# Attention and a gated FFN on 8 cores: a new schedule, and score matmuls over 64 or 65 rows in place of 128

## The chip, the cores and the metric

The kernel runs on the 8 cores of one Trainium2 chip. Each core takes two of the sixteen batches and does the whole computation on them; nothing passes between cores. The metric is the device time of the slowest core in microseconds, and what is compared is the median of several runs. A profile is one execution, shown for one core; unless another is named, it is core 2, the slowest of that execution.

## The reference

```python
def _layernorm(x, axis=-1, eps=1e-05):
    m = jnp.mean(x, axis=axis, keepdims=True)
    v = jnp.var(x, axis=axis, keepdims=True)
    return (x - m) / jnp.sqrt(v + eps)

# x, ctx_1024: (16, 256, 256) f32; 16 heads of 16; window 64; hidden 768
def _L0_xattn_ref(q, k, v, W_proj, b_proj):
    qh, kh, vh = ...   # (batch, head, token, 16)
    scores = jnp.einsum('bhqd,bhkd->bhqk', qh, kh) * scale
    dist = jnp.abs(idx[None, :] - idx[:, None])
    scores = jnp.where(dist[None, None] > WINDOW, -jnp.inf, scores)
    attn = jax.nn.softmax(scores, axis=-1)
    y = jnp.einsum('bhqk,bhkd->bhqd', attn, vh)
    return y.transpose(0, 2, 1, 3).reshape(Bsz, Tlen, N_EMBD) @ W_proj.T + b_proj

def _L0_ffn_ref(x, w_gate, w_up, w_down):      # weights times 1/127
    h = jax.nn.silu(gate) * up
    return jnp.einsum('bsh,dh->bsd', h, wd)

x = x + _L0_xattn_ref(_layernorm(x), ctx_1024, ctx_1024, W_proj, b_proj)
x = x + _L0_ffn_ref(_layernorm(x), w_gate, w_up, w_down)
```

## The kernel before, in words

The code is written by hand for each engine: a block of instructions for SyncE (`sp`), GpSimd (`pool`), ScalarE (`act`), VectorE (`dve`) and TensorE (`pe`), in the order in which that engine carries them out. Semaphores tie them. There is no scheduler; the order in the source is the order on the chip, and a wait holds up all that stands behind it on its engine or queue. On-chip memory for matmul results (PSUM) has 8 banks, and a bank's reuse is a wait as well.

**The start.** X (the two batches' tokens) and the transposed context are loaded, X is normalised (`norm`, L434) and transposed by TensorE (`x_turn`, L601). A float32 value is split in two float16 parts, high and low (L326, L480 for Q; L318, L279 for K). Four slots of 16 rows of the tensors Q4 and K4 take these parts: Q high, high, low, low against K high, low, high, low, by DMAs that copy a part into a slot (L223, L277, L282). A contraction over these 64 rows is the float32 product of a head's 16 elements. Row 64 of K4 is a constant, row 64 of Q4 a shift: minus the maximum of the scores of each query. Rows 65 to 127 of Q4 are zeros, and those of K4 the constant, written by memsets (L272, L418): all score matmuls contract 128 rows. Matmuls of `ident` with itself (L775, "fills") stand where TensorE would otherwise have nothing to do; their results are not used.

**The loop.** The 32 pairs of batch and head go in 8 groups of 4, one for each step k of a loop. A step does the following on TensorE:
- `scores_inner(k)` (masks L648, scores L652 and L654) and `scores_outer(k)` (masks L628 and L630, scores L634 and L636): scores with the queries in the rows, for the maxima alone. The window's masks are added by matmuls of 64 rows from `ident_twice` and `masks`.
- `scoresT(k-2)` (L683): the scores again, with keys in the rows and the shift in row 64, two heads at a time in four PSUM banks. ScalarE takes the exponential of each (`exps`, L335), GpSimd zeroes what is out of the window (`mask`, L299, two heads at a time).
- `sum_heads` (L700): float32 matmuls of the probabilities with `vals`, the context with ones beside it, which give the weighted sums and their divisors at once. Sums of groups 0 and 1 both stand in step 4, and from there on `sum_heads(k-3)` stands at a step's end. ScalarE copies the result (`heads_copy`, L339).
- `neg_turn(k)` (L665, L666): transposes of the negated maxima that VectorE takes from both kinds of scores (L489 inner, L485 outer). ScalarE copies them (`neg_copy`, L330), and SyncE brings them into row 64 of Q4 (`shift`, L229). `scoresT(g)` waits for shift g.

**The tail.** Heads are turned (`heads_turn`, L713), divided by their sums, turned again (`y_turn`, L719) and projected (`project`, L728); X gets projection and bias (L511), is normalised a second time (L425, L430, and an inverse root by Newton steps of VectorE from L453 to L462, L434), turned (`x2_turn`, L601) and split (`xh`, L348; `xl`, L518). Then come 13 units of `gate_up` (L752), each with Silu (L355), a product (L527) and a split (`hh` L360 on ScalarE, `hl` L306 on GpSimd or VectorE), and as many of `down` (L767), five units behind. `out` is stored by SyncE (L248).

Of the kernel before, what the change touches and what calls it, by code (L numbers as in the profile page):

```python
# [15 lines left out]
P = 128  # L22
# [15 lines left out]

# [9 lines left out]

TWO_BANKS = (G - 3) * GROUP
# [14 lines left out]

GU_BANK = [(0, 1, 2)[n % 3] if n < HT else (0, 1, 2, 5, 6)[(n - HT) % 5] for n in range(NU)]
# [6 lines left out]
def build_program():  # L74
# [23 lines left out]
    with es:  # L98
        psum = es.enter_context(nc.psum_tensor("psum", [P, 8, 512], F32))


# [4 lines left out]
        eps = sb("eps", [P, 1], F32)  # L106
        rstd1 = sb("rstd1", [P, NT], F32)
        xn1 = sb("xn1", [P, NT, D], F32)
        st2 = sb("st2", [P, NT, 6], F32)
        mv2 = sb("mv2", [P, NT, 2], F32)  # L110
        rstd2 = sb("rstd2", [P, NT], F32)
        negvar2 = sb("negvar2", [P, NT], F32)
        newton = sb("newton", [P, NT], F32)
        newton3 = sb("newton3", [P, NT], F32)
# [11 lines left out]
        ident = sb("ident", [P, P], F32)  # L126
        ident_twice = sb("ident_twice", [BLK, 2, BLK], BF16)
        masks = sb("masks", [BLK, 2, BLK], BF16)
        neg = sb("neg", [P, G, 2, GROUP], F32)
# [24 lines left out]
        s_ones_v, s_ones_k, s_vals = sem("vals_ones"), sem("k_rows_filled"), sem("vals_ready")  # L154
        s_zero_q = sem("q_rows_zeroed")
        s_eps = sem("eps_ready")
# [5 lines left out]
        s_q4_last, s_k4_last = sem("q_last_slot_stacked0"), sem("k_last_slot_stacked1")  # L162
# [9 lines left out]
        s_st2, s_mv2, s_rs2, s_xn2 = sem("stats2"), sem("mv2"), sem("rstd2"), sem("normed2")  # L172
# [6 lines left out]
        bank_a, bank_av, bank_in, bank_out = psum[:, 0, :], psum[:, 5, :], psum[:, 6, :], psum[:, 7, :]  # L179

        bank_neg = bank_av[0:GROUP, T:2 * T]

        def slot_rows(dst, slot, b):
            return dst[slot * DH:(slot + 1) * DH, b].rearrange("d (h u) t -> d h (u t)", u=DT)

# [3 lines left out]
        def bank_b(r):  # L189
            return psum[:, 1 + r // 2, (r % 2) * 3 * BLK:(r % 2 + 1) * 3 * BLK]  # L190

        def bank_st(n):
            banks = (3, 4, 6, 7) if n < TWO_BANKS else (3, 4) if n < TWO_BANKS + GROUP else (3, 4, 1, 2)
            return psum[:, banks[n % len(banks)], :]

        def bank_tile(i):

            return psum[:, (7, 6, 3, 4)[i], :]  # L200


        def bank_x2(b, u):
            return (bank_in, (bank_out, bank_av)[b])[u]
# [4 lines left out]
        def bank_down(i):  # L209

            return (bank_out[:, 0:D], bank_out[:, D:2 * D], psum[:, 3, 0:D], psum[:, 4, 0:D])[i]

        with nc.Block() as block:

            @block.sync
            def _(sp):
                for b in range(B):
                    sp.dma_start(X[:, b * QT:(b + 1) * QT, :], x_in[:, b * QT:(b + 1) * QT, :]).then_inc(ld_x[b], 16)

                def stack(dst, parts, b, part, slots, ready, done):  # L220
                    sp.wait_ge(ready, b + 1)
                    for slot in slots:
                        sp.dma_start(slot_rows(dst, slot, b), parts[:, part, b].rearrange("p u t -> p (u t)")).then_inc(done, 16)  # L223


                def shift(g):
# [4 lines left out]
                stack(K4, kparts, 0, 0, (0, 2), s_kh, s_k4[0])  # L231
                stack(K4, kparts, 0, 1, (1, 3), s_kl, s_k4[0])
                stack(Q4, qparts, 0, 0, (0, 1), s_qh, s_q4[0])
                stack(Q4, qparts, 0, 1, (2,), s_ql, s_q4[0])
                sp.dma_start(ctxs[:], ctx_in).then_inc(ld_v, 16)
                stack(K4, kparts, 1, 0, (0, 2), s_kh, s_k4[1])
                stack(K4, kparts, 1, 1, (1,), s_kl, s_k4[1])
                stack(Q4, qparts, 1, 0, (0, 1), s_qh, s_q4[1])
                stack(Q4, qparts, 1, 1, (2, 3), s_ql, s_q4[1])
                shift(0)  # L240
                sp.dma_start(bias[:], bias_in.partition_broadcast(P)).then_inc(ld_bias, 16)
                shift(1)
# [9 lines left out]
            def _(pool):  # L252
# [49 lines left out]
                for g in range(G):  # L302
                    mask(g)
# [596 lines left out]
```

## Time and profile before

| | |
|---|---|
| median of 3 runs | 94.14 us (93.69 to 94.24) |
| profiled execution, span of core 2 | 92.2 us |
| the same execution, spans of the 8 cores | 86.8 to 92.2 us |
| TensorE busy on core 2 | 72.9 us, 79% of the span |
| VectorE, ScalarE, GpSimd busy | 47.6, 38.9, 35.1 us |

The span runs from the first to the last instruction of a core; the device time of a run has some time around it. The profiled execution has no time of its own but its span, so that a sum made against the span needs what lies between 92.2 and 94.14 added. Times in the rows are microseconds from the start of the core's span.

### The profile page before, as it was taken

To read this page: it belongs to the slowest core of one execution; us is meant where nothing else is said; L and a number is where in the kernel's file an instruction comes from. 1 tells how busy PE (TensorE), PEld (TensorE's weight loads), DVE (VectorE), ACT (ScalarE), POOL (GpSimd) and SP (SyncE) were. 2 spreads that over 40 slices of the span, in tenths; PEclk is the share of its full clock that TensorE was granted. 3 is DMA by queue.
4 is the path that set the end of the run, shared out by engine and by line. 5 is a ranking of instruction groups with operands and counts; after the bars stand their busy time and mean duration, and the time that the engine had idled before them with its cause. 6 is when DMAs were issued, how large, how long until landed. Compare 5 with 4: busy or idle time off the path is not lost.

```text
span 92.2 us, 2112 instructions; the slowest of 8 cores (86.8 to 92.2 us)
## 1 busy us (share of the span) xinstructions
PE 72.9 (79%) x648; PEld 50.4 (55%) x648; DVE 47.6 (52%) x119; ACT 38.9 (42%) x94; POOL 35.1 (38%) x90
## 2 busy tenths in 40 slices
PE   0780296359999299989999999988776987899970
PEld 0770296337364255454555477855635865688940
DVE  2407976406334214442284356379552898517980
ACT  1508127200103275352565746781454242646720
POOL 5906607231000077933538757696000053530000
PEclk9999759995555555555899999999999999999999
DMA  0781957999999997000000000000000000000303
GB/s 0 188 259 27 150 59 158 130 263 112 112 123 171 211 174 148 4 4 4 7 1 1 7 1 0 1 7 0 0 0 0 0 0 4 0 7 3 114 0 114
DMA packets 4202, 5.91 MB, mean 64 GB/s; under 512 B 512, under 2 KB 2976, under 8 KB 4192
## 3 DMA queue, kind: packets, MB, share of 16 engines
q1 hardware_dynamic: 3376, 3.82, 23.3%
q0 software_dynamic: 528, 1.44, 10.6%
q10 hardware_dynamic: 288, 0.52, 2.3%
q8 instruction: 5, 0.08, 0.4%
q14 instruction: 5, 0.04, 0.2%
HBM read 4.33 MB, written 0.52 MB: 53 GB/s over the span
## 4 chain that ended last, share of the span: by engine, by line
PE 48%; DMA 18%; DVE 16%; issue 9%; ACT 3%; POOL 1%; DVEq 1%; ACTq 0%; POOLq 0%; SPq 0%
PE psum L683 8%; DMA Q<-negT 7%; DMA X<-x 6%; PE psum L752 6%; DMA Q<-qparts 5%; PE psum L700 5%; PE psum L652 5%; PE psum L767 4%; PE psum L648 4%; DVE xn L434 4%; PE psum L634 3%; PE psum L728 2%; DVE X L511 2%; DVE newton L462 2%; PE psum L665 2%
## 5 line engine op out<-in xcount | busy, mean ns | idle before, releaser
L299 POOL TENSOR_SCALAR_AFFINE_SELECT probs<-probs 128x128 f32<-128x128 f32 (+1 forms) x64 | 20.5, 360 | 10.4 <-ACT probs L335 10.4
L335 ACT ACTIVATE probs<-psum 128x384 f32<-128x384 f32 x32 | 13.8, 485 | 8.1 <-PE psum L683 7.8
L489 DVE TENSOR_REDUCE neg<-psum 128x4 f32<-128x768 f32 x8 | 7.7, 958 | 14.7 <-PE psum L654 14.7
L775 PE MATMUL psum<-ident 128*128 128x128 f32 x56 | 11.5, 375 | 2.8 <-POOL masks L263 2.8
L775 PEld LDWEIGHTS psum<-ident 128*128 128x128 f32 x56 | 10.4, 280 | 3.4 <-issue 3.4
L683 PE MATMUL psum<-Q,K 128*128 128x192 f16 x64 | 9.6, 290 | 1.7 <-DMA Q<-negT 1.7
L330 ACT ACTIVATE negT<-psum 4x256 f16<-4x256 f32 x8 | 3.0, 373 | 16.1 <-PE psum L666 16.1
L306 POOL TENSOR_TENSOR hl<-hf,hh 128x256 f16<-128x256 f32 x6 | 4.0, 675 | 14.2 <-ACT hh L360 14.2
L700 PE MATMUL psum<-probs,vals 128*32 128x192 f32 x128 | 7.8, 369 | 1.0 <-POOL probs L299 0.7
L485 DVE TENSOR_REDUCE neg<-psum 128x4 f32<-128x512 f32 x8 | 5.5, 690 | 5.2 <-PE psum L636 5.1
L683 PEld LDWEIGHTS psum<-Q,K 128*128 128x128 f16 x64 | 6.0, 112 | 4.0 <-issue 2.9
L601 PE MATMUL psum<-ident,xn 128*128 128x128 f32 x16 | 3.0, 317 | 6.2 <-DVE xn L434 6.2
L648 PE MATMUL psum<-masks,ident_twice 64*128 64x128 bf16 x32 | 5.4, 259 | 2.4 <-DMA Q<-qparts 2.4
L527 DVE SCALAR_TENSOR_TENSOR hf<-psum,gs 128x256 f32<-128x256 f32 (+1 forms) x13 | 5.1, 398 | 3.9 <-ACT gs L355 2.5
L654 PE MATMUL psum<-K,Q 128*64 128x192 f16 x32 | 7.1, 313 | 0.0
L652 PE MATMUL psum<-K,Q 128*64 128x192 f16 x32 | 7.0, 313 | 0.0
L360 ACT ACTIVATE hh<-hf 128x256 f16<-128x256 f32 (+1 forms) x13 | 5.2, 397 | 4.2 <-DVE hf L527 3.9
L355 ACT ACTIVATE gs<-psum 128x256 f32<-128x256 f32 (+1 forms) x13 | 4.7, 362 | 5.3 <-PE psum L752 5.2
L767 PE MATMUL psum<-wdT,hh 128*128 128x256 f16 x24 | 5.7, 272 | 0.7 <-POOL hl L306 0.4
L752 PE MATMUL psum<-xh,wgT 128*128 128x256 f16 (+1 forms) x26 | 6.1, 264 | 0.1
L752 PE MATMUL psum<-xl,wgT 128*128 128x256 f16 (+1 forms) x26 | 6.1, 264 | 0.0
L752 PE MATMUL psum<-xh,wuT 128*128 128x256 f16 (+1 forms) x26 | 6.1, 264 | 0.0
(83 smaller groups left out, 139.1 us busy)
## 6 DMA issues: line engine op xcount, KB each, us to landing
K<-kparts SPq DMA_DIRECT2D x7, 128.0 KB, 4.8
Q<-qparts SPq DMA_DIRECT2D x7, 128.0 KB, 9.3
X<-x SPq DMA_DIRECT2D x2, 256.0 KB, 6.0
ctxT_f<-ctxT ACTq DMA_DIRECT2D x2, 256.0 KB, 6.1
ctxs<-ctx SPq DMA_DIRECT2D x1, 512.0 KB, 6.1
out<-yo SPq DMA_DIRECT2D x4, 128.0 KB, 1.9
wgT<-wg POOLq DMA_DIRECT2D x1, 384.0 KB, 12.1
wuT<-wu POOLq DMA_DIRECT2D x1, 384.0 KB, 13.7
```

Of the source, the lines that this page charges most:

```text
L299: nc.gpsimd.affine_select(out=p, in_=p, compare_op=ALU.is_ge, fill=0.0, base=base, pattern=[[0, 2], [step, n]], channel_multiplier=cm).the ...
L335: nc.scalar.activation(probs[:, n], bank_st(n)[:, 0:2 * BAND], ACT.Exp, scale=DH ** -0.5).then_inc(s_P, 1)
L485: nc.vector.tensor_reduce(neg[:, g, 0], bank_a.rearrange("p (r k) -> p r k", r=GROUP), AX_X, ALU.max, negate=True).then_inc(s_mA, 1)
L489: nc.vector.tensor_reduce(neg[:, g, 1].rearrange("p (a r) -> p a r", a=2), psum[:, 1:3, 0:2 * BAND].rearrange("p a (r k) -> p a r k", r=2) ...
L648: mm(sides[:, :, c, :], ident_twice[:].rearrange("p a k -> p (a k)"), m.unsqueeze(1).to_broadcast([BLK, 2, BLK]), start=c == 0, stop=False ...
L652: mm(bank_b(r)[0:BLK], q[:, BLK:2 * BLK], k[:, 0:3 * BLK], start=False, stop=r % 2 == 1, skip_group_check=True)
L654: last = mm(bank_b(r)[BLK:P], q[:, 2 * BLK:3 * BLK], k[:, BLK:4 * BLK], start=False, stop=r % 2 == 1, skip_group_check=True)
L683: last = mm(bank_st(n)[:, q * BAND:(q + 1) * BAND], K4[:, b, h0 + r, q * P:(q + 1) * P], Q4[:, b, h0 + r, q * WINDOW:q * WINDOW + BAND], s ...
L700: last = mm(bank_av[VW * r:VW * (r + 1), q * WINDOW:q * WINDOW + BAND], vals[:, b * QT + q, h0 + r, :], probs[:, GROUP * g + r, q * BAND:( ...
L752: last = mm(bank_gu(n)[:, half * T + lo:half * T + hi], w[:, u, j * P:(j + 1) * P], part[:, b, u, lo:hi], start=u == 0 and v == 0, stop=u ...
L767: last = mm(bank_down(b * QT + q), part[:, b, j, q * P:(q + 1) * P], wdT[:, j, :], start=j == 0 and v == 0 and (b == 1 or q == 0), stop=j ...
L775: mm(bank[:, 0:P], ident[:], ident[:], start=True, stop=True)
```

## The change

- **Rows.** `scores_inner` and `scores_outer` contract Q4 and K4 over rows 0 to 63, `scoresT` over 0 to 64. The memsets of half of Q4 and K4 go; one row of K4 per batch is set in their place (VectorE and GpSimd).
- **Loads.** X and transposed context go out batch by batch on SyncE's queue, in the order X0, ctxT0, X1, ctxT1. SyncE then stacks K and two slots of Q of batch 0, and has nothing but the eight shifts behind that. ScalarE's queue takes the other Q stacks, the context, the bias and the projection's weights. GpSimd loads the weights of the FFN when the context has landed.
- **Masks.** At the start the masks are spread to 128 rows once (`spread_masks`), and added by 2 matmuls for the inner scores and 1 for the outer ones where there were 4 and 2.
- **Engines.** `neg_copy` moves from ScalarE to VectorE, `add_bias` from VectorE to GpSimd, the ones of `vals` from ScalarE to GpSimd. GpSimd masks 4 heads at a time, 2 in the last group. The inverse root of the second normalisation is one `pow` on GpSimd in place of Newton's steps on VectorE. ScalarE loads Silu's table ahead of the tail.
- **Banks.** scoresT has three banks (it waits for the exponential three heads back); a bank of its own goes to the sums.
- **Order on TensorE.** `neg_turn(k)` of the first two groups stands behind the next inner scores, fills number 8, 10 and 6 ahead of the loop (8, 8 and 4 before) and 5 and 5 in steps 0 and 1 (3 and 2). scoresT goes in pairs in each step from 2, `sum_heads(k-3)` in each from 3. The order of the loop's end is in the second piece below. `down` lags `gate_up` by 3 units, not by 5.

```diff
+OUTER, INNER, STS, SUMS, MISC = 0, 1, (3, 4, 5), 6, 7
+FILL_X0, FILL_X1, FILL_ST = 8, 10, 6
+FILL_STEP = (5, 5, 0)
...
-                nc.scalar.activation(negT[:, g, :], bank_neg, ACT.Copy, scale=1.0 / SHIFT).then_inc(s_nc, 1)
...
+                for g in range(G - 1):
+                    mask(g, GROUP)
...
+                    if g == G - 2:
+                        pool.wait_ge(s_half, 1)
+                        root2(0)
+                mask(G - 1, 2)
...
-                        q, k = Q4[:, b, h0 + r], K4[:, b, h0 + r]
+                        q, k = Q4[0:ROWS, b, h0 + r], K4[0:ROWS, b, h0 + r]
...
-                            last = mm(bank_st(n)[:, q * BAND:(q + 1) * BAND], K4[:, b, h0 + r, q * P:(q + 1) * P],
-                                      Q4[:, b, h0 + r, q * WINDOW:q * WINDOW + BAND], start=True, stop=True)
+                            last = mm(bank_st(n)[:, q * BAND:(q + 1) * BAND], K4[0:ROWS + 1, b, h0 + r, q * P:(q + 1) * P],
+                                      Q4[0:ROWS + 1, b, h0 + r, q * WINDOW:q * WINDOW + BAND], start=True, stop=True)
...
+                        if n >= 3:
+                            pe.wait_ge(s_P, n - 2)
...
+                        mm(sides[:, :, 0:3:2, :], ident_b[:], mask_in[:].unsqueeze(1).to_broadcast([P, 2, 2, BLK]),
+                           start=True, stop=False, skip_group_check=True)
...
+                    nc.gpsimd.tensor_tensor(rstd2[:, t], var2[:, t], neghalf[:], ALU.pow).then_inc(s_rs2, 1)
...
+                for n in range(3, HT):
                     gate_up(n)
-                    if n == 3:
-                        down(0)
-                down(1)
+                    down(n - 3)
```

SyncE's queue ahead of the loop and in it, before. Names in brackets are what an instruction waits for; `kparts` and `qparts` are the split parts, `negT` the shifts.

```order
L223 DMA Q<-qparts 16x8x512 [waits q_high]
L223 DMA Q<-qparts 16x8x512
L223 DMA Q<-qparts 16x8x512 [waits q_low]
L235 DMA ctxs<-ctx 128x1024
L223 DMA K<-kparts 16x8x512 [waits k_high]
...
L223 DMA Q<-qparts 16x8x512 [waits q_low]
L223 DMA Q<-qparts 16x8x512
L229 DMA Q<-negT 1x4x256 [waits neg_copied]
L241 DMA bias_all<-bias 128x256
L229 DMA Q<-negT 1x4x256 [waits neg_copied]
L243 DMA wpT<-wp 128x512
L229 DMA Q<-negT 1x4x256 [waits neg_copied] x6
```

The same queue, now:

```order
L208 DMA X<-x 128x512
L209 DMA ctxT_f<-ctxT 128x512
L210 DMA X<-x 128x512
L211 DMA ctxT_f<-ctxT 128x512
...
L220 DMA Q<-qparts 16x8x512 [waits q_high]
L220 DMA Q<-qparts 16x8x512 [waits q_low]
...
L232 DMA Q<-negT 1x4x256 [waits neg_copied] x8
```

The context, bias, projection weights and four Q stacks of batch 1 no longer stand ahead of or between the shifts on this queue; the K stacks of batch 1 still do.

TensorE from the outer scores of step 7 to the turn of the second normalisation, before:

```order
L713 MATMUL psum<-ident,heads 128x128 x4
L683 MATMUL psum<-Q,K 128x192 x4
L700 MATMUL psum<-probs,vals 32x192 x8
L665 MATMUL psum<-ident,neg 4x2x64
L666 MATMUL psum<-ident,neg 4x128
L719 MATMUL psum<-ident,y 128x128 x4
L683 MATMUL psum<-Q,K 128x192 x8
L728 MATMUL psum<-wpT,yT 128x256 x4
L683 MATMUL psum<-Q,K 128x192 x4
L700 MATMUL psum<-probs,vals 32x192 x8
L683 MATMUL psum<-Q,K 128x192 x4
L700 MATMUL psum<-probs,vals 32x192 x8
```

The same stretch now, from `neg_turn(7)` (behind it the code has `scoresT(6)` in halves, `scoresT(7)` in one piece):

```order
L624 MATMUL psum<-ident,neg 4x128
L665 MATMUL psum<-ident,heads 128x128 x4
L635 MATMUL psum<-Q,K 128x192 x4
L673 MATMUL psum<-ident,y 128x128 x2
L635 MATMUL psum<-Q,K 128x192 x4
L673 MATMUL psum<-ident,y 128x128 x2
L682 MATMUL psum<-wpT,yT 128x256 x2
L650 MATMUL psum<-probs,vals 32x192 x8
L682 MATMUL psum<-wpT,yT 128x256 x2
L635 MATMUL psum<-Q,K 128x192 x8
L650 MATMUL psum<-probs,vals 32x192 x8
L558 MATMUL psum<-ident,xn 128x128 x4
```

All eight matmuls of `scoresT(7)` now stand behind both projections and `sum_heads(5)`; before, four of them stood ahead of that sum. `x2_turn(0)` stands ahead of `sum_heads(7)`, and `gate_up(0)` ahead of `heads_turn(2)` and `(3)`.

## Rows read from the trace of the kernel before

**Rows 1.** The page: the span in 40 slices, TensorE's granted clock in tenths.

```profile
PEclk9999759995555555555899999999999999999999
```

**Rows 2.** Span and mean granted clock of the core.

```profile
core 2: 92.2 us, clock 0.852
```

**Rows 3.** The chain of waits, core 2: start, duration (us), what.

```profile
1.06 5.56 DMA X<-x
...
14.28 5.01 DMA Q<-qparts
...
25.49 6.16 DMA Q<-negT
```

**Rows 4.** The timeline of core 2, start: start, duration, engine, line, operation, [idle before].

```profile
8.53 2.36 DVE L434 TENSOR_SCALAR xn<-X,mv,rstd 128x256 f32<-128x256 f32 x2
...
8.94 1.80 POOL L272 MEMSET K<- 64x2048 f32 x1
...
11.03 1.09 PE L601 MATMUL psum<-ident,xn 128*128 128x128 f32 x4 [4.46 <-DVE xn L434]
...
12.92 0.69 DVE L480 TENSOR_TENSOR qparts<-psum,qparts 128x512 f16<-128x512 f32 x1 [0.19 <-ACT qparts L326]
...
14.53 0.73 DVE L434 TENSOR_SCALAR xn<-X,mv,rstd 128x256 f32<-128x256 f32 x2
...
15.52 0.63 PE L601 MATMUL psum<-ident,xn 128*128 128x128 f32 x4 [0.74 <-DVE xn L434]
```

**Rows 5.** The chain of waits, core 1.

```profile
31.38 4.39 DMA Q<-negT
```

**Rows 6.** Transfers into Q on core 2, from issue to landing.

```profile
DMA to landing us min/median/max: 3.3/7.1/10.6
```

**Rows 7.** Stretches, core 2: us, busy of PE, PEld, DVE, ACT, POOL, clock, DMA, GB/s.

```profile
36.00:40.00 4.00, 4.00 (x31) 2.16 (x32) 1.99 (x4) 1.66 (x5) 2.96 (x10) 0.50 0.11 22
...
44.00:48.00 4.00, 4.00 (x56) 2.17 (x55) 1.79 (x3) 2.35 (x7) 1.57 (x6) 0.93 0.02 5
```

**Rows 8.** Stretches of core 4.

```profile
24.00:28.00 4.00, 0.20 (x8) 0.04 (x2) 1.01 (x2) 1.05 (x2) 0.00 (x0) 0.86 1.16 154
...
28.00:32.00 4.00, 2.97 (x20) 1.78 (x22) 0.62 (x1) 1.88 (x5) 1.92 (x5) 0.50 1.16 206
```

**Rows 9.** The timeline of core 1, TensorE, step 3.

```profile
32.35 0.67 PE L683 MATMUL psum<-Q,K 128*128 128x192 f16 x4
```

**Rows 10.** The timeline of core 2, TensorE, steps 3 and 4.

```profile
33.58 0.39 PE L648 MATMUL psum<-masks,ident_twice 64*128 64x128 bf16 x2
...
35.15 0.82 PE L683 MATMUL psum<-Q,K 128*128 128x192 f16 x4
...
37.58 0.39 PE L648 MATMUL psum<-masks,ident_twice 64*128 64x128 bf16 x2
...
39.15 0.37 PE L665 MATMUL psum<-ident,neg 128*4 128x128 f32 x1
...
40.71 1.51 PE L700 MATMUL psum<-probs,vals 128*32 128x192 f32 x16 [0.33 <-issue]
```

**Rows 11.** The same, from the first masks of step 6 to those of 7.

```profile
48.79 0.28 PE L648 MATMUL psum<-masks,ident_twice 64*128 64x128 bf16 x2
...
52.34 0.28 PE L648 MATMUL psum<-masks,ident_twice 64*128 64x128 bf16 x2
```

**Rows 12.** The timeline of core 2, tail: last outer scores, projections, sum 7, gate_up 0.

```profile
54.63 0.22 PE L636 MATMUL psum<-K,Q 128*64 128x128 f16 x1
...
57.85 1.97 PE L728 MATMUL psum<-wpT,yT 128*128 128x256 f32 x8
...
63.78 0.86 PE L700 MATMUL psum<-probs,vals 128*32 128x192 f32 x16 [0.36 <-POOL probs L299]
...
66.66 0.27 PE L752 MATMUL psum<-xh,wgT 128*128 128x256 f16 x1
```

**Rows 13.** The page: GpSimd's subtractions; busy, mean ns, idle before.

```profile
L306 POOL TENSOR_TENSOR hl<-hf,hh 128x256 f16<-128x256 f32 x6 | 4.0, 675 | 14.2 <-ACT hh L360 14.2
```

More of the change, by code:

```diff
@@ L372, in _ @@
                 q_high(1)
-                first, second = range(0, GROUP // 2), range(GROUP // 2, GROUP)
-                for k in range(G):
-                    if k >= 2:
-                        exps(k - 2, first)
-                        if k == 2:
-                            neg_copy(k)
-                        if k == 4:
-                            heads_copy(0)
-                        exps(k - 2, second)
-                    if k != 2:
-                        neg_copy(k)
-                    if k == 1:
-                        act.wait_ge(ld_v, 16)
-                        nc.scalar.activation(vals[:, :, :, 0:DH], ctxs[:].rearrange("p q (h d) -> p q h d", d=DH), ACT.Copy).then_inc(s_vals, 1)
-                    if k == G - 1:
-                        yT_copy(0)
-                    if k >= 4:
-                        heads_copy(k - 3)
@@ L391, in _ @@
-                exps(G - 2, first)
-                exps(G - 2, second)
-                exps(G - 1, first)
+                q_stack(1, 0, 0)
+                q_stack(1, 0, 1)
+                q_stack(1, 1, 2)
+                q_stack(1, 1, 3)
+                act.dma_start(bias[:], bias_in.partition_broadcast(P)).then_inc(ld_bias, 16)
+                act.dma_start(wpT[:], wp_in).then_inc(ld_wp, 16)
+                act.wait_ge(ld_v, 16)
+                nc.scalar.activation(vals[:, :, :, 0:DH], ctxs[:].rearrange("p q (h d) -> p q h d", d=DH), ACT.Copy).then_inc(s_vals, 1)
@@ L394, in _ @@
+                for g in range(G - 1):
+                    exps(g, range(0, 2))
+                    if g >= 2:
+                        heads_copy(g - 2)
+                    exps(g, range(2, GROUP))
+                exps(G - 1, range(0, 2))
                 heads_copy(G - 3)
-                exps(G - 1, second)
+                exps(G - 1, range(2, GROUP))
+                act.wait_ge(s_warm, 2)
+                nc.scalar.activation(warm[:], eps[:], ACT.Silu)
                 heads_copy(G - 2)
@@ L622, in scores_outer, with mask_inner @@
+                def mask_inner(g):
+                    if g >= 1:
+                        pe.wait_ge(s_mB, g)
+                    for a in range(2):
+                        sides = psum[:, INNER + a, 0:2 * BAND].rearrange("p (r c k) -> p r c k", r=2, c=3)
+                        mm(sides[:, :, 0:3:2, :], ident_b[:], mask_in[:].unsqueeze(1).to_broadcast([P, 2, 2, BLK]),
+                           start=True, stop=False, skip_group_check=True)
                 def scores_outer(g):
                     b, h0 = g // NG, g % NG * GROUP
-                    before, behind = masks[:, 0], masks[:, 1]
@@ L637, in scores_outer @@
+                        last = mm(bank_outer[BLK:P, outer(r)].rearrange("p (c k) -> p c k", c=2), q[:, 3 * BLK:4 * BLK], far,
                                   start=False, stop=r == GROUP - 1, skip_group_check=True)
@@ L801, in _ @@
                         scoresT(k - 2, second)
[L802 to L805 removed]
+                    if k >= 3:
                         sum_heads(k - 3)
[L807 to L811 removed]
+                    if k >= 2:
@@ L812, in _ @@
                         neg_turn(k)
-                neg_turn(G - 1)
+                heads_turn(1)
+                scoresT(G - 2, first)
                 y_turn(0)
+                scoresT(G - 2, second)
                 y_turn(1)
-                scoresT(G - 2, range(GROUP))
                 project(0)
+                sum_heads(G - 3)
                 project(1)
-                scoresT(G - 1, first)
-                sum_heads(G - 3)
-                scoresT(G - 1, second)
+                scoresT(G - 1, range(GROUP))
@@ L847, in _ @@
-                for n in range(NU - 5, NU):
+                for n in range(NU - 3, NU):
                     down(n)
```

400 lines of the change are left out of this document (187 added, 213 removed).

## The prediction

> **What bounds the kernel now.** I read the slices first, for TensorE's row and for its granted clock. The clock is at its lower level (1.2 GHz, shown as 5) from the tenth to the nineteenth slice, and at 2.4 GHz behind that [rows 1]. The cores come next: the slowest, core 2, spans 92.2 us at a mean clock of 0.852 [rows 2], and the others come out sooner. So what sets the end is mostly how long a core spends at the lower clock, and that has two parts: when the clock falls, and when it comes back.
>
> The chain of waits on core 2 gives the start: X (5.56 us), then a Q stack that GpSimd issues at 14.28 and that takes 5.01, then the first shift row, issued at 25.49 and 6.16 on its way [rows 3]. The timeline shows what lies between: a pair of normalisations that takes 2.36 us while GpSimd fills half of K, against 0.73 for the same pair later, and four transposes of 1.09 and of 0.63 [rows 4]. Shift 0 is a transfer of 2 KB; on core 1 shift 1 takes 4.39 [rows 5], stacks of Q take 3.3 to 10.6 [rows 6].
>
> The last view is the table of stretches. From 36 to 40 TensorE on core 2 is busy for all 4.00 us at the clock 0.50; from 44 to 48 it is as busy at 0.93 [rows 7]. Busy time alone does not tell when the clock comes back. On core 4 TensorE is busy for 0.20 of 4 us, its clock falls, and is 0.50 in the next 4 us although it is busy for 2.97 [rows 8]. On core 1 the clock is back at 32.35 (four scoresT matmuls in 0.67, where the same four take 0.82 at half clock) [rows 9, 10]; that is step 3, and no sum of heads stands ahead of step 4 in the code. So it comes back on full-height score matmuls, early on one core and 12 us later on another, under the same instructions: the loop as it is lies near the edge of what brings it back. The loop is TensorE's: a step without sums takes 4.00 us at half clock (33.58 to 37.58) and one with sums 3.55 at full clock (48.79 to 52.34) [rows 10, 11].
>
> **The start.** Step 0 begins on core 2 at 19.29, when the Q stack lands. Four terms:
> - The filling of K (1.80 us on GpSimd) becomes one row. The normalisation beside it should take the other pair's 0.73 instead of 2.36: 1.6 us sooner. The cover of the new GpSimd work (ones of vals) lies earlier.
> - The four transposes come behind more fills, at full clock: 0.63 for 1.09, 0.5 sooner.
> - X now stands alone at the head of one queue, with ctxT behind it, where four loads went out together. Bounds 0 and -1; I take -0.7.
> - Q slot 3 goes out by ScalarE's queue as soon as q_low ends (12.92 + 0.69 = 13.61), not at 14.28: 0.7 sooner. Its landing (3.3 to 10.6) is left as it is.
>
> Together 3.5: step 0 begins at 15.8.
>
> **Shifts and the clock.** Before, 6.1 us pass from the start of step 0 to the issue of shift 0. VectorE copies now, at the end of its maxima, and the clock is full for more of it: I take 5.0, so the issue is at 20.8. It lands 4.39 to 6.16 later; nothing is queued ahead of it, but GpSimd's weights and ScalarE's loads still move, so 5.0: 25.8, against 31.65 before. TensorE has only outer(1), five fills, inner(2) and neg_turn(1) until then, and is out of work by about 23. Some 3 us of waiting let the clock fall, as on core 4 [rows 8]. The rest of step 2 at half clock is 35.15 to 37.58 and one neg_turn of 0.38 [rows 10], 2.8 us: step 3 begins at 28.6.
>
> **The loop.** Masks: two matmuls of 256 columns by 128 rows for four by 64 rows and narrower outputs; the columns streamed change little, 0 per step, -0.3 to +0.2. The score matmuls stream the same columns over half the rows: by rows of one clock level their time is that of columns, so 0 too (I know no row that differs in height alone; a gain of up to 0.3 per step stays in the range). Each step from 3 on carries one sum (before, step 4 carried two and step 3 none). What matters is the clock. The change halves the height of every inner and outer score matmul and of scoresT, which is all that fills a step but masks and sums. If the array's work, rows counted, is what brings the clock back, and the full-height loop ran 12 us on core 2 before it came back, the half-height one does not get there. I forecast half clock through all of the loop. Steps 3 to 6 then take 4.00 + 1.51 (sum, half clock) + 0.4 (neg_turn) = 5.9 each: 52.2. Step 7 up to the end of its outer scores is inner 1.57, a scoresT pair and outer 1.6: 55.4. Before, that point is 54.63 + 0.22 = 54.85 [rows 12].
>
> VectorE's maxima and exps have slack in a step of 5.9, and three scoresT banks instead of four cost nothing there. At 3.55 they could hold TensorE.
>
> **The tail.** Before it is 92.2 - 54.85 = 37.35. Three terms:
> - The new order puts scoresT(7) behind both projections and a sum; before, half of scoresT(7) stood behind the projections, and the sum behind that. The projections end later for the clock (0.98 each at full). exps(7) are then late, GpSimd masks (7) behind the root, and sum_heads(7), at 63.78 before, is late by up to 3; gate_up(0), 66.66 before, by 2.7, since xh stands behind heads_copy(7) on ScalarE. Gate_up(1) and (2) then fill waits for y, and Newton's steps on VectorE and the table load in the tail are gone: about 1.2 comes back. Net +1.5, bounds -2 and +4. The root on GpSimd (pow, 128x2) has no row; GpSimd's nearest is 0.675 for 128x256 [rows 13], and it may be slower than that per element: 0.3 to 2, I take 0.5, within those bounds.
> - Down lags gate_up by 3 units where it lagged by 5: TensorE meets hidden_low sooner. +0.5 (0 to +2).
> - The clock is back only with sums and projections that fill 128 rows, some 6 us into the tail: these cost 1.6 more (half of a stretch that is some 3.5 us of TensorE).
>
> Span 55.4 + 37.35 + 1.5 + 0.5 + 1.6 = 96.35. Profiled span and median of the runs differ by 94.14 - 92.2 = 1.9 before, and I add it: **98.3 us**.
>
> The page "TensorE: Matmul & The Clock Gate" of the Trainium skill says, in the sections on what happens and on why it matters for kernels, that the gate follows how busy TensorE is, and that a matmul of few rows takes as long as one of 128. The trace bears out only the second half: it shows 4.00 of 4.00 us busy at 0.50. By that rule the height would not matter, and the sum would be the first rival's.
>
> **Rivals.**
> 1. Height does not matter, and the clock comes back at latest with the first sums, which are a step earlier now. Then step 3 ends at 34.5, steps 4 to 6 take 3.55 each, step 7 1.9: 47.05, and 48 with waits for exps in three banks. With the tail at 39.35 that is 87.4, or **89.3**. For it: the clock came back at 40.71 to 44 with sums on most cores; against: core 1 came back without them, and 4.00 of 4.00 busy at 0.50 did nothing on core 2. It decides from its place on: each step that runs at full clock saves 5.9 - 3.55 = 2.35, so that two such steps (the clock back before 46.5) bring the kernel under the 94.14 of now.
> 2. The clock never falls, since shift 0 comes sooner and fills cover it. The loop is then 3.55 a step from 25.8 or earlier, with a tail of 39.35: 82.6, or **84.5**. Against it: 3 us without work, where core 4's clock fell with 0.20 busy in 4 [rows 8].
> 3. Shifts land no sooner. ScalarE's and GpSimd's loads share the DMA engines with the 2 KB rows (154 and 206 GB/s in [rows 8]), so that shift 0 takes 9 to 10 us: **102**. The Trainium skill's page "DMA: Bandwidth & Descriptors" says under "Issuing engines are not separate DMA queues" that another issuing engine brings no other DMA engine; the trace agrees that a 2 KB shift takes 6.16 when loads are in flight.
> 4. Half clock as forecast, but the new tail costs nothing, or gains: 96.35 - 1.5 - 0.5 - 1 or a little less, **94.5 to 95.3**.
>
> **How the numbers follow.** Forecast 0.50 (half clock and a longer tail, 96 to 101.5, slower); rival 1 0.20 (faster), 2 0.06 (faster), 3 0.06 (slower), 4 0.18 (a third of it faster or the same, within 1%, which is about what a measurement of this kernel can tell from no change). Faster 0.32 with the low ends of rival 4 and of the tail's bounds; within 1% 0.10; slower 0.58. The range leaves out rival 2 and the far end of 3: 88.5 to 101.5. The forecast's own is 96 to 101.5.
>
> **What would show it.** In the profile after: step 0's first mask matmul at 15.8; shift 0 issued at 20.8 and landed by 25.8, with a wait of 3 us before scoresT(0); the granted clock at 0.50 from there to the end of the loop, steps of 5.9; sum_heads(7) some 3 us later against the end of outer(7), gate_up(0) 2.7; TensorE waiting for hidden_low in the second batch. It is wrong if the clock is at 1.0 while inner and outer scores run back to back, if the loop's end is before 50, or if the stretch behind it is below 37.

## The result: 103.25 us, slower by 9%

The changed kernel takes 103.25 us (median of 5 runs, 102.28 to 104.26) against 94.24 (93.69 to 95.66) for the kernel before, run beside it. The ratio is 1.094, with a 95% interval of 1.085 to 1.102. The forecast had the direction; 103.25 lies outside its range, 1.75 us above the upper end. The profiled execution took 103.25 with a slowest core of 101.7 us. Some executions of any kernel here are slower on one half of the chip; the ratios leave them out, and without them newton, bothfill and early7 have medians of 106.7, 91.7 and 88.9 for the 107.51, 92.06 and 89.93 given below (the profiles of bothfill and early7 are such executions).

The page of the changed kernel, core 6: TensorE's busy tenths and its clock, in 40 slices of the span.

```profile
PE   0876830999608899798888995458996842999970
PEclk9999998557995555999999999755899997558999
```

The lower clock is there in four stretches: at the start, for four slices in the loop, and twice in the tail. Before there are two, a short one at the start and ten slices in the loop [rows 1]; in that tail it never fell until the last stores. Cores 2 and 6 of the same execution:

```profile
core 2: 99.4 us, clock 0.863
...
core 6: 101.7 us, clock 0.849
```

Core 2 has a higher mean clock than it had before (0.852, [rows 2]) and takes 7.2 us longer. By span and mean clock an estimated 27 us of it pass at the lower level in both kernels (on core 6, 31 for 27). So the loss is not mainly clock.

**The start.** The first normalisation and its turn on core 2, to be read beside [rows 4]:

```profile
5.90 1.61 DVE L422 TENSOR_SCALAR xn<-X,mv,rstd 128x256 f32<-128x256 f32 x2
...
7.65 1.09 PE L558 MATMUL psum<-ident,xn 128*128 128x128 f32 x4 [0.67 <-DVE xn L422]
```

The normalisation begins 2.6 us sooner and takes 1.61 for 2.36; the turn takes 1.09, as before. From the chains of waits, first core 2, then core 6 (start, duration, what). They answer to [rows 3].

```profile
10.31 5.78 DMA Q<-qparts
...
21.85 6.61 DMA Q<-negT
```

```profile
10.74 7.13 DMA Q<-qparts
...
24.82 5.99 DMA Q<-negT
```

The Q stack goes out 4 us sooner than the 14.28 of before, but step 0 begins at 16.2 to 18.2 on the eight cores where it began at 17.2 to 19.4, since the stack takes 5.8 to 7.1 us. Shift 0 takes 5.4 to 6.9 us on the eight cores. On core 6 it has its queue to itself: the last K stack went out at 15.0, and none took longer than 9.0. The first scoresT begins at 28.5 to 30.9, and at 29.0 to 31.8 before.

**The loop.** TensorE on core 6: the inner masks of steps 3 to 6, the first sum of heads, and the last outer scores.

```profile
33.95 0.63 PE L591 MATMUL psum<-mask_in,ident_b 128*128 128x256 bf16 x2
...
37.57 1.51 PE L650 MATMUL psum<-probs,vals 128*32 128x192 f32 x16
...
39.40 0.63 PE L591 MATMUL psum<-mask_in,ident_b 128*128 128x256 bf16 x2
...
44.01 0.38 PE L591 MATMUL psum<-mask_in,ident_b 128*128 128x256 bf16 x2
...
47.61 0.38 PE L591 MATMUL psum<-mask_in,ident_b 128*128 128x256 bf16 x2
...
52.71 0.22 PE L598 MATMUL psum<-K,Q 64*64 64x128 f16 x1
```

Step 3 takes 5.45 us at half clock, step 5 takes 3.60 at full clock. The clock is back during step 4 on this core, behind the first sum. The loop ends at 52.9 on this core and at 50.6 to 53.9 on all; before, at 54.85 on core 2 [rows 12] and at 49.2 to 54.9 on all. On the mean of the cores the change is 0.9 us ahead here.

**The tail.** TensorE on core 6: scoresT(7), sum 7, gate_up(0), the second pair of projections, the turn of the second batch, a down, gate_up(6).

```profile
60.58 0.66 PE L635 MATMUL psum<-Q,K 65*128 65x192 f16 x6
...
66.02 1.51 PE L650 MATMUL psum<-probs,vals 128*32 128x192 f32 x16
...
68.98 0.37 PE L709 MATMUL psum<-xh,wgT 128*128 128x256 f16 x1 [1.46 <-DVE xl L479]
...
74.55 1.68 PE L682 MATMUL psum<-wpT,yT 128*128 128x256 f32 x7
...
83.85 0.63 PE L558 MATMUL psum<-ident,xn 128*128 128x128 f32 x4
...
86.28 0.37 PE L722 MATMUL psum<-wdT,hh 128*128 128x256 f16 x1 [1.80 <-POOL hl L303]
...
87.08 0.42 PE L709 MATMUL psum<-xh,wgT 128*128 128x256 f16 x1
```

Read against the end of the last outer scores, sum 7 begins at 13.1 us (8.9 before), gate_up(0) at 16.1 (11.8), x2_turn(1) at 30.9 (23.5), gate_up(6) at 34.1 (25.3), and the span ends at 48.8 (37.4). Each part of the tail loses: 4.3, 3.1, 1.4 and 2.6 us. The last is clock alone, as the stretches of core 6 show (us, busy of PE, PEld, DVE, ACT, POOL, clock, DMA share, GB/s):

```profile
66.00:70.00 4.00, 2.54 (x22) 1.26 (x22) 0.76 (x2) 0.94 (x3) 0.00 (x0) 0.50 0.00 0
...
86.00:90.00 4.00, 3.72 (x18) 2.63 (x19) 0.30 (x1) 0.80 (x2) 0.80 (x2) 0.50 0.00 0
```

Ahead of both TensorE waited in pieces of 1.5 to 1.8 us. What it waited for in the FFN's first half (68 to 90 us; wait, sum, times, longest):

```profile
PE psum L722 <- POOL hl L303: 3.6, 3, 1.8
...
PE psum L709 <- DVE xl L479: 1.5, 1, 1.5
```

### The profile page after: what moved, and what is told of

It is laid out like the page before. It is cut to its first block, busy times and chain, and to the rows that moved or that the text cites. A ratio compares the mean times of both kernels' runs of the same rounds, so it can differ in the third digit from the quotient of the medians.

```text
span 101.7 us, 2024 instructions; the slowest of 8 cores (99.4 to 101.7 us)
## 1 busy us (share of the span) xinstructions
PE 73.9 (73%) x639; PEld 52.1 (51%) x639; DVE 43.3 (43%) x101; ACT 34.6 (34%) x85; POOL 33.0 (33%) x67
## 3 DMA queue, kind: packets, MB, share of 16 engines
q1 hardware_dynamic: 2656, 2.90, 15.4%
q10 hardware_dynamic: 1296, 1.70, 11.5%
## 4 chain that ended last, share of the span: by engine, by line
PE 47%; DMA 17%; issue 10%; DVE 9%; ACT 9%; POOL 3%; DVEq 0%; SPq 0%; ACTq 0%; POOLq 0%
PE psum L709 9%; DMA Q<-qparts 7%; PE psum L650 7%; DMA Q<-negT 6%; PE psum L635 5%; DMA ctxT_f<-ctxT 4%; PE psum L609 4%; PE psum L722 4%; ACT probs L331 3%; PE psum L682 3%; PE psum L591 2%; PE psum L729 2%; DVE xn L422 2%; PE psum L558 2%; PE psum L665 2%
## 5 line engine op out<-in xcount | busy, mean ns | idle before, releaser
L331 ACT ACTIVATE probs<-psum 128x384 f32<-128x384 f32 x32 | 14.1, 497 | 27.3 <-PE psum L635 27.3
L279 POOL TENSOR_SCALAR_AFFINE_SELECT probs<-probs 128x256 f32<-128x256 f32 (+2 forms) x36 | 16.3, 488 | 12.3 <-ACT probs L331 12.3
L635 PE MATMUL psum<-Q,K 65*128 65x192 f16 x64 | 9.7, 277 | 4.7 <-DMA Q<-negT 4.0
L729 PE MATMUL psum<-ident 128*128 128x128 f32 x68 | 11.6, 337 | 0.0
L303 POOL TENSOR_TENSOR hl<-hf,hh 128x256 f16<-128x256 f32 x6 | 4.0, 669 | 16.8 <-ACT hh L356 16.8
L635 PEld LDWEIGHTS psum<-Q,K 65*128 65x128 f16 x64 | 5.4, 107 | 7.5 <-issue 6.5
L709 PE MATMUL psum<-xh,wgT 128*128 128x256 f16 (+1 forms) x26 | 7.4, 307 | 2.3 <-DVE xl L479 1.5
L447 DVE TENSOR_SCALAR negT<-psum 4x256 f16<-4x256 f32 x8 | 3.3, 412 | 12.2 <-PE psum L624 12.2
L709 PE MATMUL psum<-xl,wgT 128*128 128x256 f16 (+1 forms) x26 | 7.4, 307 | 0.0
L591 PE MATMUL psum<-mask_in,ident_b 128*128 128x256 bf16 x16 | 4.0, 343 | 4.3 <-DMA Q<-qparts 4.3
L709 PE MATMUL psum<-xl,wuT 128*128 128x256 f16 (+1 forms) x26 | 7.1, 298 | 0.0
L722 PE MATMUL psum<-wdT,hl 128*128 128x256 f16 x24 | 6.6, 296 | 0.0
L650 PEld LDWEIGHTS psum<-probs,vals 128*32 128x32 f32 x128 | 4.0, 121 | 4.3 <-issue 3.7
```

The costliest lines, as they stand in the source:

```text
L279: nc.gpsimd.affine_select(out=p, in_=p, compare_op=ALU.is_ge, fill=0.0, base=base, pattern=[[0, size], [step, n]], channel_multiplier=cm). ...
L331: nc.scalar.activation(probs[:, n], bank_st(n)[:, 0:2 * BAND], ACT.Exp, scale=DH ** -0.5).then_inc(s_P, 1)
L591: mm(sides[:, :, 0:3:2, :], ident_b[:], mask_in[:].unsqueeze(1).to_broadcast([P, 2, 2, BLK]), start=True, stop=False, skip_group_check=True)
L635: last = mm(bank_st(n)[:, q * BAND:(q + 1) * BAND], K4[0:ROWS + 1, b, h0 + r, q * P:(q + 1) * P], Q4[0:ROWS + 1, b, h0 + r, q * WINDOW:q * ...
L650: last = mm(psum[VW * r:VW * (r + 1), SUMS, q * WINDOW:q * WINDOW + BAND], vals[:, b * QT + q, h0 + r, :], probs[:, GROUP * g + r, q * BAN ...
L709: last = mm(bank_gu(n)[:, half * T + lo:half * T + hi], w[:, u, j * P:(j + 1) * P], part[:, b, u, lo:hi], start=u == 0 and v == 0, stop=u ...
```

## The experiments

Marks of the tail in us behind the end of the last outer scores, on the slowest core of each profile, taken from its timeline; the medians are of all runs of a kernel.

| kernel | median | loop ends | sum 7 | gate_up(0) | x2_turn(1) | gate_up(6) | end |
|---|---|---|---|---|---|---|---|
| before | 94.24 | 54.9 | 8.9 | 11.8 | 23.5 | 25.3 | 37.4 |
| changed | 103.25 | 52.9 | 13.1 | 16.1 | 30.9 | 34.1 | 48.8 |
| rows128 | 100.66 | 51.8 | 13.1 | 16.0 | 31.1 | 34.2 | 47.8 |
| before64 | 101.93 | 59.8 | 11.5 | 14.6 | 26.3 | 28.1 | 40.2 |
| order | 99.63 | 54.2 | 12.1 | 15.9 | 27.2 | 30.4 | 43.8 |
| lag5 | 100.11 | 53.3 | 13.1 | 16.0 | 30.2 | 32.1 | 44.0 |
| newton | 107.51 | 52.8 | 14.7 | 17.6 | 33.9 | 37.1 | 51.7 |
| tailfill | 101.07 | 53.8 | 14.5 | 16.8 | 30.5 | 33.4 | 45.6 |
| both | 94.68 | 54.7 | 12.1 | 15.8 | 25.2 | 27.1 | 39.0 |
| both128 | 92.20 | 51.7 | 12.1 | 15.4 | 25.4 | 27.3 | 39.3 |
| mask64 | 110.36 | 59.4 | 14.2 | 17.1 | 32.2 | 35.3 | 49.8 |
| fill128root | 89.40 | 50.4 | 11.6 | 14.1 | 23.5 | 25.4 | 37.4 |
| beforefill | 93.53 | 54.3 | 8.9 | 11.8 | 23.5 | 25.3 | 37.6 |

### Rows alone, on either kernel

**rows128**: the changed kernel with 128 rows.

```diff
-q, k = Q4[0:ROWS, b, h0 + r], K4[0:ROWS, b, h0 + r]
+q, k = Q4[:, b, h0 + r], K4[:, b, h0 + r]
...
```

> The changed kernel with all score contractions over 128 rows again (row 64 and up of K4 the constant, of Q4 zeros, set by one memset each on VectorE before X lands and one behind q_low(1); GpSimd's memset of one row becomes one of 64 rows). Theory A (the height of a contraction does not matter, the clock comes back with the sums, and what is lost is lost in the tail): 103 within 1%, the clock back at 38 to 46 as now. Rival B (rows are counted in what brings the clock back): the clock is back a step or two earlier on most cores, at 32 to 40, and the time falls to 98 to 101.

Measured: 100.66 (100.06 to 101.26), 2.6 us below the changed kernel. Clock, core 0:

```profile
PEclk9999999557996559999999999955699999669998
```

It is back at 34 to 38 us on all cores, where the changed kernel has it back at 38.75 to 45.75. The tail is as long. Theory A fell on this; B's mechanism held and its time just about.

**before64**: the kernel before with 64 and 65 rows (the same edit the other way round).

> The kernel before with nothing changed but the rows that the score matmuls contract: 64 in the inner and outer ones, 65 in scoresT. Theory A: 94 within 1%, the clock back at 42 to 46 as before. Rival B: the clock comes back one to two steps later or not before the tail, 96 to 100.

Measured: 101.93, ratio 1.088 (1.081 to 1.096). The plainest row of the study is its clock on core 0:

```profile
PEclk9999999975555555555555555589999999999999
```

Half clock to 62 to 65.5 us on all eight cores, to the end of the loop, on the same columns. It isn't for want of work; core 2 in the middle of its loop, to be read beside [rows 7]:

```profile
44.00:48.00 4.00, 4.00 (x35) 2.09 (x34) 1.55 (x2) 1.69 (x5) 0.99 (x5) 0.50 0.00 1
```

The loop ends 6 us later on the mean of the cores, and the clock, back only in the tail, makes that longer too (38.8 to 40.2 us for 37.4). B was right, and its price was too low.

**mask64**: the changed kernel with its masks by matmuls of 64 rows.

```diff
-mm(sides[:, :, 0:3:2, :], ident_b[:], mask_in[:]..., start=True, ...)
+for c, m in ((0, masks[:, 0]), (2, masks[:, 1])):
+    mm(sides[:, :, c, :], ident_twice[:]..., m..., start=c == 0, ...)
```

> The changed kernel with its masks added by matmuls of 64 rows, four for the inner and two for the outer scores, as before; the score matmuls stay at 64 and 65 rows. The same columns, fewer rows. Theory F (rows are counted in what brings the clock back, and the mask matmuls of 128 rows are what tips the changed kernel's loop over, where the kernel before with 64 rows stayed at half clock to 62 to 65): the clock stays at half through the loop, the loop is 6 to 12 us longer, 108 to 114. Rival G (the regular sums from step 3 on tip it over): the clock is back at 38 to 46, 103 within 1%.

Measured: 110.36 (110.13 to 110.7). Core 7:

```profile
PEclk9999999599855555555555589995579999769997
```

The half clock of the forecast, to 62 to 65 us on all cores; the loop ends 6 us later than in the changed kernel. The expectation's "same columns" holds for the inner masks; the outer ones are now two matmuls that run side by side, each for half of the outputs. A step at half clock takes 5.55 us for 5.45, so that the matmuls' own time is almost none of the 6 us. So the height of the mask matmuls decides whether the clock comes back in the changed kernel's loop; the split of the outer ones is the one other difference. The regular sums alone do not bring it back.

### The tail: order and lag

**order**: TensorE's order of before from y_turn(1) on.

```diff
 y_turn(1); project(0)
-sum_heads(G - 3); project(1); scoresT(G - 1, range(GROUP)); sum_heads(G - 2)
-x2_turn(0); sum_heads(G - 1); gate_up(0); heads_turn(2); heads_turn(3)
-gate_up(1); y_turn(2); y_turn(3); gate_up(2); project(2); project(3)
+project(1); scoresT(G - 1, first); sum_heads(G - 3); scoresT(G - 1, second)
+sum_heads(G - 2); sum_heads(G - 1); x2_turn(0); heads_turn(2); heads_turn(3)
+gate_up(0); y_turn(2); y_turn(3); project(2); project(3); gate_up(1); gate_up(2)
```

> The changed kernel with TensorE's order of before from y_turn(1) on: both projections, half of scoresT(7), sum 5, the other half, sums 6 and 7, x2_turn(0), heads_turn(2), heads_turn(3), gate_up(0), y_turns, projections, gate_up(1). Theory A (the new order makes gate_up(0) 4 us late against the end of the loop: 16.0 us in the changed kernel, 11.8 before): 3 to 4 us faster than the changed kernel, 99 to 100. Rival C (what is late there is the root on GpSimd and the masks behind it, not the order): under 1 us, 102 to 103.

Measured: 99.63, the size of theory A, but not its place: gate_up(0) stands where it stood (15.9 for 16.1). So the order is not what makes gate_up(0) late. The gain comes behind it. Core 5: the projections of the second batch and its root on GpSimd.

```profile
72.02 1.97 PE L682 MATMUL psum<-wpT,yT 128*128 128x256 f32 x8 [0.33 <-ACT yT L339]
```

```profile
77.32 0.69 POOL L288 TENSOR_TENSOR rstd<-var,neghalf 128x2 f32<-128x2 f32 x1
```

They come 17.8 and 23.1 us behind the loop's end; in the changed kernel, with gate_up(1) and (2) in front, 21.6 and 26.8:

```profile
77.97 0.17 DVE L470 TENSOR_SCALAR var<-mv 128x2 f32<-128x2 f32 x1
...
79.77 0.69 POOL L288 TENSOR_TENSOR rstd<-var,neghalf 128x2 f32<-128x2 f32 x1
...
80.58 0.99 DVE L422 TENSOR_SCALAR xn<-X,mv,rstd 128x256 f32<-128x256 f32 x2 [1.75 <-POOL rstd L288]
```

What stood ahead of those projections, the two gate_ups above all, filled a wait of TensorE and put back the second batch's normalisation, on which the rest of the tail hangs. (The edit moves heads_turn(2) and (3) and sum 7 as well; none of these was tried alone.) Besides, the root begins 1.6 us behind its variance, since it stands behind a subtraction on GpSimd that has to wait itself.

**lag5**: down five units behind gate_up (the loop of before).

```diff
 for n in range(3, HT):
     gate_up(n)
-    down(n - 3)
-down(HT - 3)
+    if n == 3:
+        down(0)
+down(1)
...
```

> The changed kernel with down five units behind gate_up, as before, in place of three. Theory A (down waits for hidden_low: 3.6 us of waiting on GpSimd's hl in the tail, and the clock falls behind it): 2 to 3 us faster than the changed kernel, 100 to 101. Rival C (what TensorE waits for moves only to gate_up and its banks): within 1% of 103.

Measured: 100.11 (98.9 to 100.69), as theory A had it. The downs of batch 0 wait 0.4 us in all for 3.6, and what stands between x2_turn(1) and gate_up(6) falls from 3.2 us to 1.9; the clock does not fall a second time (83 to 90 us), which gives 11.9 us for 14.7 from there to the end.

**both**: the two together.

> The changed kernel with the order of before from y_turn(1) on and with down five units behind, together. Alone they gave 3.6 and 3.1 us. Theory A (they are different waits, one ahead of gate_up(0), one in the FFN): both add up, 96 to 97. Rival E (both only keep the clock from falling at the same place): 98 to 99.

Measured: 94.68, ratio 1.011 (0.996 to 1.026). 8.6 us, more than the 6.8 of the two apart, and below the 96 to 97 of theory A. Its tail has one stretch at the lower clock, of 3.5 us, on each core; why the two together give more was not tested. **both128** is both with 128 rows:

> The kernel of the run before this one with all score contractions over 128 rows. If the 2.6 us that the rows gave alone come from the loop (clock back at 34 to 38 and not at 38 to 46), they come again: 93.5 to 94.5, at the level of the kernel before. If they came from elsewhere, under 1 us.

Measured: 92.20 (91.8 to 93.36), ratio 0.983 (0.965 to 1.001): the rows give their 2.5 us once more, and the clock is back at 33.5 to 37.5 on all cores.

**newton**: root by Newton steps on VectorE.

> The changed kernel with the second normalisation's inverse root by Newton steps on VectorE, as before, and no pow on GpSimd. In the changed kernel GpSimd waits 2.0 us for the variance and takes 0.7 for the root ahead of mask(7), which begins 1.4 us after its first two exponentials are done. Theory A (the root in front of the masks costs): sum 7 comes about 1.3 us sooner and the normalised values 1 to 1.7 later; 101.5 to 103. Rival C (VectorE's steps are longer than the root they replace, on the path of both batches): 103.5 to 105.

Measured: 107.51, worse than even rival C had it. Sum 7 comes 1.6 us later, not sooner: x2_turn(0) stands ahead of it on TensorE and waits for the normalised values. x2_turn(1) comes 3.0 later. The root on GpSimd (0.69 to 0.71 us) is worth 3.5 to 4.3 us in this order.

### The waits and the clock

**tailfill**: fills in three waits of the tail.

```diff
+pe.wait_ge(s_nc, G)
+fill(6, OUTER)
 x2_turn(0)
 sum_heads(G - 1)
+fill(5, INNER)
 gate_up(0)
...
 x2_turn(1)
+fill(8, INNER)
```

> The changed kernel with fills (ident by ident, 0.25 us each at full clock, into banks that are free there) where TensorE waits in the tail: 6 ahead of x2_turn(0), 5 ahead of gate_up(0), 8 behind x2_turn(1). Theory A (the waits of the new tail let the clock fall, at 64 to 66 and 83 to 87 on the cores of the changed kernel, for 3 to 7 us each, in which a gate_up takes 1.7 us for 0.87): the clock stays up, 3 to 4 us faster, 99 to 100. Rival D (the tail waits for VectorE and ScalarE, and a faster TensorE only waits longer): within 1% of 103.

Measured: 101.07, 2.2 us faster. From 60 us on the clock stays up on all cores. Core 6, the only one on which it falls behind the loop:

```profile
PEclk9999999655579555558999759999999999999999
```

Theory A held by its mechanism, but its 3 to 4 us came on the mean of the cores and not on the slowest: the tail takes 44.5 us for 48.2 on that mean, 45.6 for 48.8 on the slowest core, and the median gives 2.2. With the clock up, x2_turn(1) still comes 29 to 30.5 us behind the loop's end. So 2 to 4 us of the tail's 11 are clock; the others are not.

**bothfill, fill128, fill128root**: 15 fills ahead of scoresT(0) and 8 ahead of sum 7, on both, on both128, and with the root of batch 0 between the halves of mask(7).

```diff
+if k == 2:
+    fill(15, STS[2])
 if k >= 2:
     scoresT(k - 2, first)
```

> The run with both (94.68) with 15 fills in the wait for shift 0 in step 2 (4.0 to 4.7 us) and 8 ahead of sum 7 (2.5 us of waiting on the masks). Theory H (the rows matter only through the clock, which a wait without work lets fall): the clock does not fall at 28 to 31, nor in the tail, and the loop of steps 3 to 5 gains 2.4 us each: 88 to 90. Rival J (with 64 rows the clock falls in the loop all the same): 92 to 95.

> The same with 128 rows. Theory H: the same time as the run before this one within 1%, 88 to 90. Rival J: 2 us or more below that run.

> The run before this one with the root of batch 0 between the two halves of mask(7) in place of ahead of both. GpSimd's masks of the first two heads begin up to 1.3 us sooner; sum 7, which waits 2.5 us for them, up to 0.7: 0.5 to 0.8 us faster. Rival: the normalised values come later by 1.3 and x2_turn(0) with them, which stands behind sum 7: no change or 0.5 slower.

Measured: bothfill 92.06, ratio 0.973 (0.964 to 0.982); fill128 90.39, ratio 0.958 (0.951 to 0.965); fill128root 89.40, ratio 0.947 (0.937 to 0.957). H fell in part: both times miss its 88 to 90, and the rows still give 1.4 to 1.7 us. Stretches of core 2 in bothfill (64 and 65 rows):

```profile
30.00:32.00 2.00, 1.38 (x17) 0.86 (x17) 0.42 (x1) 1.03 (x3) 0.53 (x1) 1.00 0.88 173
32.00:34.00 2.00, 1.47 (x16) 1.09 (x17) 1.00 (x3) 0.71 (x2) 1.15 (x3) 0.91 0.78 121
34.00:38.00 4.00, 4.00 (x35) 1.83 (x33) 1.51 (x3) 1.74 (x4) 2.27 (x5) 0.50 0.24 48
38.00:42.00 4.00, 4.00 (x38) 2.59 (x41) 1.89 (x3) 2.02 (x5) 1.88 (x5) 0.50 0.01 3
```

and of core 2 in fill128 (128 rows):

```profile
28.00:30.00 2.00, 0.83 (x8) 0.64 (x6) 0.00 (x0) 0.00 (x0) 0.00 (x0) 1.00 1.08 213
30.00:32.00 2.00, 1.39 (x17) 0.87 (x17) 0.60 (x1) 1.21 (x3) 0.53 (x1) 1.00 0.96 181
32.00:34.00 2.00, 1.66 (x21) 1.11 (x23) 1.00 (x3) 0.77 (x3) 1.33 (x3) 1.00 0.97 134
34.00:38.00 4.00, 3.85 (x55) 2.10 (x53) 2.51 (x5) 1.94 (x6) 2.98 (x7) 1.00 0.20 39
```

With half the rows the clock fell at 33.5 on this core and stayed low for 10 us of full busy time, as on two more cores; on the other five it held, at half the rows too. (Its executions of 91.5 to 91.8 us have cores at a mean clock of 0.905 to 0.924 as well; those of fill128 of 90.1 to 90.6 us have none below 0.955.) With all rows it held on this core, and on the four cores where it did fall, at 30 to 33, it was back in 3.5 us. So the rows count in how soon a fallen clock comes back; that they keep one from falling is not shown. fill128root is 5.3% faster than the kernel before and the fastest median that was measured. Its step was 1.0 us, a little above the expected.

**beforefill**: the kernel before with fills alone.

> The kernel before with fills alone added: 14 in place of 4 behind the second x_turn (the wait for the Q stacks, 2.2 to 2.4 us) and 8 ahead of scoresT(0) (1.3 to 4.9 us for shift 0). Theory H (the clock falls in these two waits and the loop pays for it): the clock stays up, or falls on few cores, and steps 1 to 4 cost 3.55 for up to 5.5: 86 to 89. Rival: the fills hold back the work behind them and the clock falls all the same: 93 to 95.

Measured: 93.53, ratio 0.991 (0.985 to 0.997): a miss of theory H, at the rival's time. The shift's wait was longer than 8 fills (2.9 and 3.1 us were left on cores 5 and 7), and on most cores the clock fell at 29 to 32 and came back at 34 to 45.

**mask2, early7, mask2early7**: what holds sum 7 and gate_up(0).

> The run fill128root (89.4) with GpSimd masking groups 5 and 6 two heads at a time, as before, in place of four. In it mask(6) begins when all four exponentials are done (0.95 us of waiting) and mask(7) 0.15 behind the exponentials of its first two. Theory K (the coarse masks make GpSimd late at the loop's end): sum 7 comes 0.3 to 0.8 us sooner, 88.6 to 89.1. Rival L (mask(7) waits for exps(7), which wait for scoresT(7)): no change within 0.5.

> The run fill128root with the first half of scoresT(7) between the two projections in place of behind both. ScalarE waits 1.5 us for it. Theory L (sum 7 is late because scoresT(7) stands behind the projections): exps(7) and what follows begin 0.9 us sooner, gate_up(0) up to 0.9: 88.5 to 89. Rival: the second projection comes 0.4 later and with it the variance and the root, which stands between the masks: no change, or 0.3 slower.

> Both edits together on fill128root. If each takes away a wait of the other's, 1 to 1.7 us: 87.7 to 88.4; if neither is the limit, 89.4.

Measured: 89.90, 89.93 and 90.07, where fill128root has 89.40. No gain is there for either theory, though early7's runs spread from 88.46 to 90.89, too widely to tell the 0.4 to 0.9 us of its theory from nothing. Sum 7 stands at 11.5 in all three, as in fill128root (11.5 to 11.6). Neither edit moved it. But the trial was blunted: the 8 fills ahead of sum 7 end at the moment at which it begins, and mask(7) ends 0.15 us before. In mask2, core 5, GpSimd around the end:

```profile
58.68 1.26 POOL L280 TENSOR_SCALAR_AFFINE_SELECT probs<-probs 128x128 f32<-128x128 f32 x4 [0.98 <-ACT probs L333]
59.90 0.72 POOL L285 TENSOR_TENSOR rstd<-var,neghalf 128x2 f32<-128x2 f32 x1
60.59 1.36 POOL L280 TENSOR_SCALAR_AFFINE_SELECT probs<-probs 128x128 f32<-128x128 f32 x4
```

The coarse masks are not the limit there, since GpSimd waits 0.98 us for exponentials. Exponentials of the second half, root and masks in a row are what is left; that this chain is the 2.2 us between 14.0 and the 11.8 of before is argued, not shown.

## Why the prediction was wrong

**The tail was mis-sized, by 7.8 us** (48.8 for 37.35 + 3.6 = 40.95). Its terms:
- Order, +1.5 forecast. Up to gate_up(0) a lateness of 2.7 was forecast and came to 4.3, but the cause given, scoresT(7) behind projections and sum, is not it: with the order of before gate_up(0) is as late (15.9). Fills ahead of sum 7 and the moved root took 2 us off it (14.1); the rest is open. The step that failed is the next: "Gate_up(1) and (2) then fill waits for y ... about 1.2 comes back". In place of a gain, 3 us were lost between gate_up(0) and x2_turn(1), and all of them came back with order. Filling TensorE's wait was read as a gain without asking what it is queued ahead of.
- Down's lag, +0.5 (0 to +2) forecast: 3.1 alone, and outside its bounds. A down three units behind meets GpSimd's subtraction (waits of 1.5 and 1.8), and the fall of the clock behind that costs as much again.
- The clock in the tail: forecast as late to come back (+1.6). It was back in the loop, and fell in the tail, twice on seven of the cores; by tailfill that is 2.2 us on the median and 3.6 on the mean of the cores.
- The root on GpSimd: 0.7 for the 0.5 taken, inside its bounds. What Newton's steps would cost in this order (3.5 to 4.3) was not seen.

**The clock in the loop: right law, wrong sum.** "Half clock through all of the loop" was wrong: it was back at 38.75 to 45.75 and the loop ended at 50.6 to 53.9, not at 55.4. The reason given, that the rows of a contraction count, was right, and three pairs of runs show it (2.6, 2.5 and 7.4 us). The failed step is "Masks: ... 0 per step": the masks were priced by columns, in the part where rows were said to count, while the change doubles their rows. With masks of 64 rows the forecast's half-clock loop is what the chip does. In place of 5.9 a step took 5.45 at half clock and 3.60 at full.

**The start: near by luck.** The last Q stack went out at 10.31 on core 2, where the sum had 10.8, but its terms were wrong: the normalisation takes 1.61 us, not 0.73, the turn 1.09, not 0.63, and the normalisation began 2.6 us sooner, where the new loads had been given 0.7. Step 0 began at 16.2 on core 2 (15.8 forecast) and at 16.5 to 18.2 elsewhere, since the stack's 5.01 was "left as it is" and became 5.8 to 7.1. Shift 0 was to land at 25.8 and landed at 28.5 (core 2) to 30.8 (core 6): issued 1 us later than forecast there, and 6.61 and 5.99 on its way for the 5.0 taken. TensorE's wait was 3.3 to 4.8 us for 3, the fall of the clock as foreseen. An empty queue did not shorten the shift's way (6.16 before). Rival 3's cause for it, other loads on the DMA engines, agrees with that; no run tests it.

**Rivals.** Rival 1 had the loop nearly (48 for 50.6 to 53.9) for the wrong reason: height does matter. The rule of the Trainium skill's page "TensorE: Matmul & The Clock Gate", section "What's actually happening", on which it leant, a gate that follows how busy TensorE has been, does not tell before64 from the kernel before, both busy for 4.00 of 4 us in the loop; the rows contracted do. The prediction says that the trace bears out the page's other half, that a matmul of few rows takes as long as one of 128, but shows no row of it; the scoresT matmuls of 65 and of 128 rows, listed at the end, do.

The errors in loop and tail had opposite signs, -2.5 and +7.8 us on core 6; on the median 4.95 was left.

## What to carry to other kernels

Price a matmul twice, by its columns for its own time and by its rows for the clock it earns the loop, and do so for every matmul that changes height, masks too. A wait of TensorE is free to fill only if nothing that is moved back by it heads the next chain: follow the batch that ends last. Edits that each close a wait should be tried together as well as apart (8.6 us for 3.6 and 3.1).

## What the runs showed of the hardware

- At the same columns and a TensorE that is busy all the time, contractions over 64 rows left the clock at 1.2 GHz for a whole loop of 40 us on all eight cores (before64), where with 128 rows it was back 4 to 15 us after the wait for shift 0 (the kernel before).
- Half the rows save no time of a matmul's own: four scoresT matmuls take 0.50 us at full clock and 0.82 at half over 65 rows, and the same over 128 [rows 10].
- A clock that had fallen around step 3 was back after 3.5 us with score matmuls of 128 rows (fill128, four cores) and after 10 us with 64 and 65 rows (bothfill, three cores), TensorE busy in both.
- A 2 KB shift took 5.4 to 6.9 us from issue to landing while other queues moved 110 to 240 GB/s, on core 6 (5.99) with nothing left ahead of it on its own; before, with Q stacks ahead of it on the same queue, it took 6.16 [rows 3].
